# Attention scores from Q and K in two float32r parts, with the products of two heads on two halves of the array's rows

## The chip, the cores and the metric

The kernel runs on all 8 cores of one Trainium2 chip. Each core works alone on its own rows; nothing is exchanged. The time is device microseconds of the slowest core. Half of the cores take the even rows of a sequence and half the odd ones, so the work is the same on each.

## The reference, cut to what matters

One transformer layer over x of shape (4, 1024, 256), 16 heads of 16 columns, and a gated feed-forward of 768 hidden columns with int32 weights.

```python
q = jnp.einsum('bsd,hde->bhse', inputs, W_q) + b_q[None, :, None, :]
k = jnp.einsum('bsd,hde->bhse', inputs, W_k) + b_k[None, :, None, :]
v = jnp.einsum('bsd,hde->bhse', inputs, W_v) + b_v[None, :, None, :]
scores = jnp.einsum('bhse,bhte->bhst', q, k) / math.sqrt(head_dim)
scores = jnp.where(causal[None, None], scores, -jnp.inf)
attn = jax.nn.softmax(scores, axis=-1)
wv = jnp.einsum('bhst,bhte->bshe', attn, v).reshape(inputs.shape[0], seq_len, -1)
return wv @ W_o.T + b_o
...
x = x + _layernorm(attention(_layernorm(x)))
x = x + _layernorm(ffn(_layernorm(x)))      # silu(x wg) * (x wu), times wd
```

## The kernel before, in words

A core owns 512 query rows of one sequence, in two halves X = 0 and 1 of 256 rows. Half 0 sees 512 keys, half 1 sees 1024. A half runs through these tasks, whose names are used below:

- `T`, `KQ`, `V`: transposes of the normalised input, then projections with float32r operands. `KQ X m` makes K (512 columns) and Q (256 columns) of the eight heads of block m.
- `KQ_p0`, `KQ_rest`, `KQ_p1`, `KQ_p2`: Q and K are split into three bfloat16 parts, each the rounding of what the one before left over (ScalarE, VectorE, GpSimd).
- `stack`: DMAs gather six combinations of parts below one another, so that one product over 6 x 16 = 96 partitions gives Q K^T of a head in nearly full precision. `q_stack` and `k_stack` hold them. Three more rows take minus the row maximum (against rows of -1 on the side of K), 99 in all.
- `max0`, `max1`: the product of 128 queries with their keys (line 1259); VectorE reads it out of PSUM, adds the mask and takes the row maximum (line 901). `split`, `turn`, `turn_out`, `shift`: the maxima of a batch of heads are split in three (GpSimd), transposed (TensorE), copied (VectorE) and sent by DMA to rows 96 to 98 of `q_stack`.
- `st`: the same product transposed, keys on partitions, now with the maximum subtracted (line 1279): unit A (256 + 192 + 64 columns of one head), C0 and C1 (2 x 256 each, half 1 only), B (4 x 128 columns of four heads). `exp` on ScalarE follows each (line 1066), a mask on GpSimd (line 797) for A and B.
- `pv`: probabilities times V for four heads, in float32, each head on its own 32 columns of the array (line 1300). `pv_out`, `norm`, `norm_out`, `wvt`: the sum is turned and divided.
- `attn`, `xt`, `gu`, `down`: output projection (line 1326) and feed-forward (line 1189), with layer norms `ln2` to `ln4` between. `w_load`, `w_square`, `w_conv`, `wide`: the int32 weights are loaded, tested and converted.

The order in which each engine runs its tasks comes out of `plan()`: a list scheduler that runs when the kernel is built. It takes each task's cost and predecessors from `tasks()`, and corrections of priority from the table `URGENCY`. Semaphores hold the engines to the data, so a wrong cost changes the order, not the result. PSUM has seven banks that the scheduler hands out, and the eighth is for `pv`.

## Time and profile before

| | before |
|---|---|
| median of 3 runs | 138.57 us (138.45 to 139.09) |
| profiled execution, its own time | 138.3 us |
| its span on the slowest core (core 6) | 136.3 us |
| spans of the 8 cores | 130.9 to 136.3 us |
| TensorE (PE) busy | 118.8 us, 87% |
| VectorE (DVE) busy | 91.5 us, 67% |
| ScalarE (ACT) busy | 83.5 us, 61% |
| GpSimd (POOL) busy | 60.1 us, 44% |

The span runs from the first to the last instruction of the core; 2.0 us of the execution's time lie around it. PE busy counts matmuls whose ends are modelled, and they overlap: how fast PE really goes is read from the distance between the starts of successive groups. PEclk is the granted clock as a share of 2.4 GHz. PEld is the load of the stationary operand, SPq the DMA queue that the sync engine fills.

### The profile page before, as it was taken

Reading aid. Unit: us, or ns where it says so; the run is one execution under the profiler, and the core shown is the slowest. Engines: PE = TensorE matmul, PEld = TensorE weight load, DVE = VectorE, ACT = ScalarE, POOL = GpSimd, SP = SyncE. Lnnn points to the kernel's source line nnn. Section 1 sums busy time; section 2 is a strip of 40 time slices with the busy share of each in tenths; the row PEclk is TensorE's granted clock in tenths of the full one; section 3 lists DMA queues with packets and bytes.
Section 4 is the critical chain, followed back from the end, with each engine's and each line's share of the span. In section 5 each row is a group of like instructions: output and inputs, shape, how many; then the busy total and the mean of one; then the engine's idle time right before and its main releaser. Section 6 shows DMA issues by size and latency. Waiting matters only on the chain.

```text
span 136.3 us, 3232 instructions; the slowest of 8 cores (130.9 to 136.3 us)
## 1 busy us (share of the span) xinstructions
PE 118.8 (87%) x1030; PEld 79.9 (59%) x1030; DVE 91.5 (67%) x272; ACT 83.5 (61%) x171; POOL 60.1 (44%) x156
## 2 busy tenths in 40 slices
PE   2769995599999999989999999999998799899920
PEld 1244992385558565455555545455774589799920
DVE  1578833637696898877799879660065349989963
ACT  3044697234792396299999999797955503656130
POOL 8220574818778066316060160171078125590280
PEclk9976999856999999999999999999999869999998
DMA  3879798530435445978100000000000000000013
GB/s 96 192 213 195 166 223 198 154 87 15 118 103 133 121 107 136 277 152 206 60 5 1 0 6 1 5 1 1 7 0 0 0 5 2 0 5 0 0 38 115
DMA packets 12682, 10.71 MB, mean 79 GB/s; under 512 B 1885, under 2 KB 12602, under 8 KB 12666
## 3 DMA queue, kind: packets, MB, share of 16 engines
q1 hardware_dynamic: 12538, 10.25, 29.7%
q0 software_dynamic: 128, 0.26, 0.8%
q8 instruction: 9, 0.15, 0.5%
q14 instruction: 7, 0.06, 0.2%
HBM read 5.12 MB, written 0.52 MB: 41 GB/s over the span
## 4 chain that ended last, share of the span: by engine, by line
PE 39%; DVE 10%; ACT 7%; issue 5%; POOL 4%; DMA 2%; POOLq 0%; SPq 0%; DVEq 0%; ACTq 0%
PE psum L1189 9%; PE psum L1300 8%; PE psum L1279 6%; ACT probs L1066 6%; PE psum L1259 6%; PE psum L1326 4%; DVE junk L901 2%; PE psum L1178 2%; POOL rstd L738 2%; DMA q_stack<-max_t 2%; DVE stats L835 2%; ACT probs_b L1066 1%; DVE prod L967 1%; DVE half_tanh L961 1%; DVE attn L849 1%
## 5 line engine op out<-in xcount | busy, mean ns | idle before, releaser
L901 DVE CUSTOM_DVE_ANT_0 junk<-psum,mask 128x256 bf16<-128x256 f32 (+1 forms) x64 | 49.2, 818 | 13.0 <-PE psum L1259 12.2
L1066 ACT ACTIVATE probs<-psum 128x512 f32<-128x512 f32 x64 | 34.9, 631 | 4.4 <-PE psum L1279 3.7
L1259 PE MATMUL psum<-k_stack,q_stack 96*128 96x512 bf16 (+1 forms) x96 | 24.8, 357 | 2.0 <-DMA k_stack<-part_k 1.3
L1279 PE MATMUL psum<-q_stack,k_stack 99*128 99x256 bf16 (+3 forms) x192 | 23.4, 247 | 0.8 <-DMA q_stack<-max_t 0.5
L1279 PEld LDWEIGHTS psum<-q_stack,k_stack 99*128 99x128 bf16 x192 | 15.0, 97 | 10.3 <-ACT probs L1066 1.9
L738 POOL TENSOR_TENSOR rstd<-var_eps,neg_half 128x1 f32<-128x1 f32 (+1 forms) x16 | 9.7, 603 | 19.7 <-DVE neg_mean L845 15.3
L1300 PE MATMUL psum<-probs,v_all 128*32 128x256 f32 (+2 forms) x320 | 16.9, 340 | 0.0
L797 POOL TENSOR_SCALAR_AFFINE_SELECT probs<-probs 128x256 f32<-128x256 f32 x24 | 9.2, 415 | 14.2 <-ACT probs L1066 14.2
L1259 PEld LDWEIGHTS psum<-k_stack,q_stack 96*128 96x128 bf16 x96 | 7.5, 99 | 9.0 <-DVE row_max L901 2.8
L1300 PEld LDWEIGHTS psum<-probs,v_all 128*32 128x32 f32 x320 | 9.0, 109 | 6.0 <-issue 2.0
L781 POOL CAST max_part<-row_max 128x4 bf16<-128x4 f32 (+2 forms) x14 | 2.6, 187 | 20.4 <-DVE row_max L901 20.2
L835 DVE BATCH_NORM_STATS2 stats<-psum 128x6 f32<-128x256 f32 x8 | 3.4, 430 | 8.3 <-PE psum L1326 7.4
L1189 PE MATMUL psum<-x_a,w_a 128*128 128x256 f32 x48 | 8.3, 288 | 0.7 <-DVE prod L967 0.7
L1118 ACT ACTIVATE half_tanh<-psum 128x512 f32<-128x512 f32 (+1 forms) x7 | 3.7, 533 | 7.7 <-PE psum L1189 7.7
L1026 ACT ACTIVATE part_k<-psum,bqk_sb 128x512 bf16<-128x512 f32 x4 | 2.7, 687 | 9.2 <-PE psum L1178 9.2
L1189 PE MATMUL psum<-x_b,w_a 128*128 128x256 f32 x48 | 8.1, 284 | 0.0
L1153 PE MATMUL psum<-ident_bf 128*128 128x512 bf16 x14 | 5.9, 577 | 2.5 <-POOL ident_bf L721 2.5
L1189 PEld LDWEIGHTS psum<-x_a,w_a 128*128 128x128 f32 x48 | 6.8, 190 | 1.0 <-DVE prod L967 0.9
L1189 PEld LDWEIGHTS psum<-x_b,w_a 128*128 128x128 f32 x48 | 6.7, 190 | 0.1
L1138 ACT ACTIVATE junk_act<-w_int 128x768 bf16<-128x768 int32 x6 | 5.4, 900 | 1.7 <-DMA w_int<-in_wg 1.7
L1066 ACT ACTIVATE probs_b<-psum 128x512 f32<-128x512 f32 x8 | 4.9, 614 | 2.3 <-PE psum L1279 2.3
L911 DVE COPY max_t<-psum 12x128 bf16<-12x128 bf16 (+2 forms) x14 | 2.9, 209 | 5.1 <-PE psum L1266 5.1
(136 smaller groups left out, 228.9 us busy)
## 6 DMA issues: line engine op xcount, KB each, us to landing
k_stack<-part_k SPq DMA_DIRECT2D x24, 128.0 KB, 2.5
q_stack<-part_q SPq DMA_DIRECT2D x20, 64.0 KB, 2.1
x_in<-in_x_keys SPq DMA_DIRECT2D x4, 256.0 KB, 5.7
w_int<-in_wg SPq DMA_DIRECT2D x4, 192.0 KB, 3.1
w_int<-in_wu SPq DMA_DIRECT2D x4, 192.0 KB, 3.1
w_int<-in_wd SPq DMA_DIRECT2D x6, 128.0 KB, 3.0
x<-in_x_own SPq DMA_DIRECT2D x1, 512.0 KB, 11.7
out<-attn SPq DMA_DIRECT2D x4, 128.0 KB, 1.7
```

The source lines that it names most:

```text
L738: nc.gpsimd.tensor_tensor(rstd[:, X, n, cols], var_eps[:, X, n, cols], neg_half[:, cols], ALU.pow)\
L797: nc.gpsimd.affine_select(out=view, in_=view, compare_op=ALU.is_ge, fill=0.0, base=1, pattern=[[0, GROUP], [2, P // 2]], channel_multiplie ...
L835: nc.vector.bn_stats(stats[:, X, n, t], src).then_inc(stat_done, 1)
L901: nc.vector.tensor_tensor_reduce(out=junk[:, at % 2, 0:n], in0=scores, in1=mask[:, S - n:], scale=1.0, scalar=MASKED, op0=ALU.add, op1=ALU ...
L1066: nc.scalar.activation(prob_unit(X, g, q, hh)[:, 0:columns(X, q)], banks("st", *a)[0][:, 0:columns(X, q)], ACT.Exp, scale=HD ** -0.5)\
L1138: nc.scalar.activation(junk_act[:, k], w_int[:, n, k * HID:(k + 1) * HID], ACT.Square, accum_out=w_square[:, a[0]:a[0] + 1]).then_inc(w_sq ...
L1153: nc.tensor.matmul(psum[:, PV_BANK].rearrange("p (a n) -> p a n", n=P), ident_bf[:], ident_bf[:].rearrange("p (a n) -> p a n", a=1).broadc ...
L1189: return nc.tensor.matmul(dst, l, r, start=start, stop=stop, skip_group_check=True)
L1259: ins = nc.tensor.matmul(bank[half][:, 0:width], q_stack[0:TERM_ROWS, X, h, t * P:(t + 1) * P], k_stack[0:TERM_ROWS, half, h, 0:width], st ...
L1279: ins = nc.tensor.matmul(to[:, at:at + n], k_stack[0:SCORE_ROWS, j // KT, g * GROUP + h, (j % KT) * P:(j % KT + 1) * P], q_stack[0:SCORE_R ...
L1300: ins = nc.tensor.matmul(psum[32 * hh:32 * hh + 32, PV_BANK, first:ROWS_Q], v_all[:, j, h * VC:h * VC + 32], src, start=opens and at == 0, ...
L1326: ins = nc.tensor.matmul(bank[t][:, 0:D], wv[:, k, t * P:(t + 1) * P], wo_sb[:, k], start=False, stop=k == DT - 1)
```

## The change

Q and K are split into two float32r parts instead of three bfloat16 ones, so three combinations of 16 rows are enough: 48 rows, and 50 with the two parts of the maximum. The even heads of a block stand on partitions 0 to 63 and the odd ones on 64 to 127 (the columns of the weights are handed over in that order). The products of two neighbouring heads then use different halves of the rows of the array. `KQ_p1` and `KQ_p2` fall away and `KQ_lo` takes the place of `KQ_rest`. `split` has two operations instead of four, and half 1 has 8 batches of maxima instead of 9. Each stacking step is now two DMAs, one per half of the partitions, and all steps of Q are issued by GpSimd. Unit B writes even heads to one bank and odd heads to another.

In `plan()` a product that follows one of the other row tile within 80 ns joins it in a step, and the matmuls of a step are issued in turn. Costs in `tasks()` are changed (a line or two below), and `URGENCY` has 247 entries instead of 27.

```diff
-PARTS = 3
-Q_TERMS = (0, 0, 0, 1, 1, 2)
-K_TERMS = (0, 1, 2, 0, 1, 0)
+PARTS = 2
+Q_TERMS = (0, 0, 1)
+K_TERMS = (0, 1, 0)
 TERM_ROWS = len(Q_TERMS) * HD
 SCORE_ROWS = TERM_ROWS + PARTS
+ROW_TILES = 2
+ROW_TILE = P // ROW_TILES
...
-               [*(range(h, h + 2) for h in range(0, H - 2, 2)), range(H - 2, H - 1), range(H - 1, H)])
+               [*(range(h, h + 2) for h in range(0, H, 2))])
...
-MAX_LIST = [(X, h, t) for X in range(HALVES) for h in range(H) for t in range(QT)]
+MAX_LIST = [(X, h, t) for X in range(HALVES) for first in range(0, H, ROW_TILES) for t in range(QT) for h in range(first, first + ROW_TILES)]
...
-STACKER = {(0, 0, 1, r): "gpsimd" for r in (0, 1, 2, 5)}
+STACKER = {(X, m, 1, r): "gpsimd" for X in range(HALVES) for m in range(DT) for r in range(len(Q_TERMS))}
...
-        add((f"max{X}_read", *k), "vector", width * 1.045 + 65, max_task(*k), max_task(*MAX_LIST[at - 1], "_read") if at else None,
+        add((f"max{X}_read", *k), "vector", width * 1.045 + 75, max_task(*k), max_task(*MAX_LIST[at - 1], "_read") if at else None,
...
+        if engine == "tensor":
+            single = steps[-1] if steps and len(steps[-1]) == 1 else None
+            if single and paired(k, single[0]) and start <= ended[single[0]] + PAIR_GAP:
+                single.append(k)
+                ns = PAIR_NS
+            else:
+                steps.append([k])
...
-            part_k = sb("part_k", [HALVES, DT, PARTS, KEYS], BF16, early)
+            part_k = sb("part_k", [HALVES, DT, PARTS, KEYS], F32, early)
-        k_stack = sb("k_stack", [HALVES, H, KEYS], BF16)
+        k_stack = sb("k_stack", [HALVES, PAIRS, KEYS], F32)
...
+            rows = slice(tile * ROW_TILE + r, tile * ROW_TILE + TERM_ROWS, len(Q_TERMS))
+            engine.dma_start(stack[rows, X, m * MP:(m + 1) * MP, :],
+                             parts[tile * ROW_TILE:(tile + 1) * ROW_TILE, X, m, part, :])\
...
-                elif kind == "KQ_rest":
+                elif kind == "KQ_lo":
...
-                elif kind == "KQ_p2":
...
-                elif kind == "KQ_p1":
...
-                    nc.gpsimd.tensor_copy(part[0], row_max[:, ring, 0:n]).then_inc(max_split, 1)
...
+                    nc.gpsimd.tensor_copy(part[:, :, 0].bitcast(F32R), whole).then_inc(max_split, 1)
+                    pool.wait_ge(max_split, no * 2 + 1)
+                    nc.gpsimd.tensor_tensor(part[:, :, 1].bitcast(F32R), whole, part[:, :, 0], ALU.subtract).then_inc(max_split, 1)
...
+            def max_products(task):
+
+                kind, X, h, t = task
+                bank, pair, n = open_banks(task), h // ROW_TILES, (X * QT + t + 1) * 2 * P
+                rows = slice(h % ROW_TILES * ROW_TILE, h % ROW_TILES * ROW_TILE + TERM_ROWS)
...
+                return [(bank[half][:, 0:width], q_stack[rows, X, pair, t * P:(t + 1) * P].bitcast(F32R),
+                         k_stack[rows, half, pair, 0:width].bitcast(F32R)) for half, width in enumerate(widths)]
...
+            for step in PE_STEPS:
+                kind, *a = task = step[0]
+                if kind in ("max0", "max1", "st"):
+                    products = [score_products(task) for task in step]
+                    most = max(len(group) for group in products)
+                    for n in range(most):
+                        for group in products:
+                            at = n - most + len(group)
+                            if at >= 0:
+                                ins = nc.tensor.matmul(*group[at], start=True, stop=True)
```

TensorE, from the last transposes ahead of the scores of half 0 to the second `KQ` of the program's middle. Before, `L1259` are score products, `L1228` transposes of `T`, and `L1178` with 128x512 and then 128x256 is `KQ 1 0`:

```order
L1228 MATMUL psum<-ident,x_in 128x128 x4
L1259 MATMUL psum<-k_stack,q_stack 128x256
L1259 MATMUL psum<-k_stack,q_stack 128x512
L1259 MATMUL psum<-k_stack,q_stack 128x256
L1259 MATMUL psum<-k_stack,q_stack 128x512
L1259 MATMUL psum<-k_stack,q_stack 128x256
L1259 MATMUL psum<-k_stack,q_stack 128x512
L1259 MATMUL psum<-k_stack,q_stack 128x256
L1178 MATMUL psum<-hid_a,wp_a 128x512 x2
```

The same stretch now, where `L1321` is a score product, `L1341` a transpose of `T`, `L1371` a `turn` and `L1247` a projection:

```order
L1321 MATMUL psum<-k_stack,q_stack 128x256 x2
L1321 MATMUL psum<-k_stack,q_stack 128x512 x2
L1341 MATMUL psum<-ident,x_in 128x128 x4
L1321 MATMUL psum<-k_stack,q_stack 128x256 x2
L1321 MATMUL psum<-k_stack,q_stack 128x512 x2
L1321 MATMUL psum<-k_stack,q_stack 128x256 x2
L1321 MATMUL psum<-k_stack,q_stack 128x512
L1371 MATMUL psum<-ident,max_part 8x128
L1321 MATMUL psum<-k_stack,q_stack 128x512
L1321 MATMUL psum<-k_stack,q_stack 128x256 x2
L1371 MATMUL psum<-ident,max_part 8x128
L1321 MATMUL psum<-k_stack,q_stack 128x512 x2
```

Seven score products stood ahead of `KQ 1 0`, and now 16 do, with the last transposes and two turns among them. `V 1` has moved too, from the end of half 0 into the middle of half 1.

GpSimd, from the scalars of the second input half on. Before, `L738` and `L742` are the layer norm's scalars, `L655` issues a stacking DMA, `L754` is `T_lo` and `L769` is `KQ_p2`:

```order
L742 TENSOR_TENSOR shift<-neg_mean,rstd 128x2
L655 DMA q_stack<-part_q 16x8x256 x4
L738 TENSOR_TENSOR rstd<-var_eps,neg_half 128x2
L742 TENSOR_TENSOR shift<-neg_mean,rstd 128x2
L754 TENSOR_TENSOR hid_b<-prod,hid_a 128x2x256
L769 TENSOR_TENSOR part_k<-rest_k,part_k 128x512
L769 TENSOR_TENSOR part_q<-rest_q,part_q 128x256
L754 TENSOR_TENSOR hid_b<-prod,hid_a 128x2x256
```

And now, where `L735` issues a stacking DMA, `L824` and `L828` are the scalars, `L840` is `T_lo`, and `L862` and `L864` are a `split`:

```order
L828 TENSOR_TENSOR shift<-neg_mean,rstd 128x2
L735 DMA q_stack<-part_q 16x4x256 x4
L735 DMA q_stack<-part_q 16x4x256 x2
L824 TENSOR_TENSOR rstd<-var_eps,neg_half 128x2
L828 TENSOR_TENSOR shift<-neg_mean,rstd 128x2
L735 DMA q_stack<-part_q 16x4x256 x4
L735 DMA q_stack<-part_q 16x4x256 x2
L840 TENSOR_TENSOR hid_b<-prod,hid_a 128x2x256
L862 CAST max_part<-row_max 128x2x2
L864 TENSOR_TENSOR max_part<-row_max,max_part 128x2x2
L840 TENSOR_TENSOR hid_b<-prod,hid_a 128x2x256
```

Twelve DMA issues now stand ahead of the first `T_lo` of half 1 on this engine, and four did before.

TensorE in the middle of half 1. Before, `L1279` are the `st` products and `L1300` is `pv`:

```order
L1259 MATMUL psum<-k_stack,q_stack 128x512 x2
L1279 MATMUL psum<-q_stack,k_stack 128x256 x4
L1259 MATMUL psum<-k_stack,q_stack 128x512
L1259 MATMUL psum<-k_stack,q_stack 128x256
L1279 MATMUL psum<-q_stack,k_stack 128x256 x2
L1300 MATMUL psum<-probs,v_all 32x256 x8
```

And now, where `L1321` is either kind of score product and `L1390` is `pv`:

```order
L1390 MATMUL psum<-probs,v_all 32x256 x8
L1321 MATMUL psum<-q_stack,k_stack 128x256 x2
L1321 MATMUL psum<-k_stack,q_stack 128x512 x2
L1321 MATMUL psum<-k_stack,q_stack 128x256 x2
L1321 MATMUL psum<-q_stack,k_stack 128x256 x4
L1390 MATMUL psum<-probs,v_all 32x256 x8
```

The rows `128x512 x2` and `128x256 x2` of the second piece are the two halves of the keys for two heads in turn, where one head's two products stood before.

## Rows read from the trace of the kernel before

**Rows 1.** The page: granted TensorE clock in 40 slices of 3.4 us, in tenths.

```profile
PEclk9976999856999999999999999999999869999998
```

**Rows 2.** Windows by stage: busy us of each engine, clock, DMA share, GB/s.

```profile
0.00:24.66 24.66, 17.61 (x79) 11.42 (x79) 12.86 (x38) 13.19 (x26) 11.14 (x29) 0.93 0.77 182
24.66:48.80 24.14, 22.75 (x149) 15.18 (x150) 17.48 (x71) 11.29 (x25) 14.27 (x34) 0.86 0.39 101
48.80:90.40 41.60, 40.56 (x444) 22.28 (x440) 34.25 (x80) 36.79 (x78) 14.86 (x56) 1.00 0.29 77
90.40:101.70 11.30, 11.25 (x144) 7.60 (x148) 3.58 (x14) 8.92 (x18) 3.80 (x12) 1.00 0.01 2
101.70:136.30 34.60, 26.65 (x232) 23.46 (x220) 23.30 (x71) 13.36 (x28) 16.07 (x29) 0.93 0.05 16
```

**Rows 3.** Waits: engine, line, for whom, us in total, times, longest.

```profile
DVE junk L901 <- PE psum L1259: 12.2, 13, 3.0
PE psum L1259 <- DMA k_stack<-part_k: 1.3, 1, 1.3
PE psum L1314 <- DVE too_wide L981: 1.2, 1, 1.2
```

**Rows 4.** Groups by shape: xcount, busy us, mean ns of one, idle before.

```profile
L1259 PE MATMUL psum<-k_stack,q_stack 96*128 96x512 bf16 x64 | 21.6, 394 | 0.8 <-DVE row_max L901 0.5
L1279 PEld LDWEIGHTS psum<-q_stack,k_stack 99*128 99x128 bf16 x192 | 15.0, 97 | 10.3 <-ACT probs L1066 1.9 <-issue 1.8 <-DVE row_max L901 1.2
L1178 PEld LDWEIGHTS psum<-xt_a,wp_b 128*128 128x128 f32 x8 | 1.6, 198 | 0.3
L1138 ACT ACTIVATE junk_act<-w_int 128x768 bf16<-128x768 int32 x6 | 5.4, 900 | 1.7 <-DMA w_int<-in_wg 1.7
```

**Rows 5.** Timeline of PE at the full clock: start, us, group, xcount.

```profile
42.00 0.40 PE L1178 MATMUL psum<-wp_b,hid_a 128*128 128x256 f32 x2
42.23 0.40 PE L1178 MATMUL psum<-wp_a,hid_a 128*128 128x256 f32 x2
...
89.31 0.60 PE L1259 MATMUL psum<-k_stack,q_stack 96*128 96x512 bf16 x2
89.75 1.31 PE L1279 MATMUL psum<-q_stack,k_stack 99*128 99x256 bf16 x8
...
92.80 0.43 PE L1300 MATMUL psum<-probs_b,v_all 128*32 128x128 f32 x8
93.16 0.39 PE L1279 MATMUL psum<-q_stack,k_stack 99*128 99x256 bf16 x2
...
94.50 1.05 PE L1279 MATMUL psum<-q_stack,k_stack 99*128 99x256 bf16 x9
95.48 1.07 PE L1300 MATMUL psum<-probs,v_all 128*32 128x256 f32 x16
96.48 0.83 PE L1279 MATMUL psum<-q_stack,k_stack 99*128 99x256 bf16 x7
...
97.90 1.99 PE L1326 MATMUL psum<-wo_sb,wv 128*128 128x256 f32 x8
99.73 0.82 PE L1279 MATMUL psum<-q_stack,k_stack 99*128 99x128 bf16 x8
```

**Rows 6.** Timeline of the start, all engines: start, us, group.

```profile
14.70 3.86 SPq L655 DMA_DIRECT2D k_stack<-part_k  x5
...
16.15 1.83 POOL L655 DMA_DIRECT2D q_stack<-part_q  x3 [0.84 <-ACT part_q L1026]
...
17.38 0.69 DVE L883 TENSOR_TENSOR part_k<-rest_k,part_k 128x512 bf16<-128x512 f32 x1 [0.93 <-ACT part_k L1044]
...
24.66 1.26 PE L1259 MATMUL psum<-k_stack,q_stack 96*128 96x256 bf16 x7 [1.25 <-DMA k_stack<-part_k]
```

**Rows 7.** Timeline of VectorE: the last read of a row maximum.

```profile
90.31 1.22 DVE L901 CUSTOM_DVE_ANT_0 junk<-psum,mask 128x1024 bf16<-128x1024 f32 x1
```

More of the change, by code:

```diff
@@ L244, in tasks @@
         two = BATCHES[no - 2] if no >= 2 else None
-        add(("split", X, b), "gpsimd", 950, max_task(*last, "_read"), two and ("turn", *two))
-        add(("turn", X, b), "tensor", 60, ("split", X, b), ("turn", *BATCHES[no - 1]) if no else None)
+        add(("split", X, b), "gpsimd", 500, max_task(*last, "_read"), two and ("turn", *two))
+        add(("turn", X, b), "tensor", 75, ("split", X, b), ("turn", *BATCHES[no - 1]) if no else None)
         add(("turn_out", X, b), "vector", 130, ("turn", X, b), two and ("shifted", *two))
@@ L400, in plan @@
         if k[0] in RING:
[L401 removed]
+            own = range(first, first + ring_of(k)[0])
             bank[k], before[k] = first, [held[n] for n in own if held[n]]
@@ L617, in prob_unit, with shifts_loaded @@
             return probs_b[:, GROUP_LIST.index((X, g)) % 2] if q == "B" else probs[:, QUAD_LIST.index((X, g, q)) % QUADS, hh]
+        def shifts_loaded(no):
+            return 16 * sum(len(row_tiles_of(*BATCHES[n])) for n in range(no % 2, no + 1, 2))
         def columns(X, q):
@@ L1025, in _ @@
                     act.wait_ge(*full("KQ", X, m, part=side))
-                    nc.scalar.activation(parts[:, X, m, 0], banks("KQ", X, m)[side][:, 0:width], ACT.Identity, bias=bqk_sb[:, 1 - side, m:m + 1])\
+                    nc.scalar.activation(parts[:, X, m, 0].bitcast(F32R), banks("KQ", X, m)[side][:, 0:width], ACT.Identity, bias=bqk_sb[:, 1 - side, m:m + 1])\
                       .then_inc(p0_done, 1)
```

343 lines of the change are left out of this document (183 added, 160 removed), and 14 rows, old and new, of the table URGENCY.

## The prediction, made before the changed kernel was run

> **What bounds the kernel now.** I read the windows by stage first [rows 2]. The span falls into five stretches: the start, up to the first score product at 24.66 us; half 0 of the attention, to 48.80; half 1, to its last row maximum at 90.40 [rows 2, 7]; what is left of half 1, to 101.70; and the output projection with the feed-forward. In the three attention stretches together (77.0 us) PE is busy 22.75 + 40.56 + 11.25 = 74.6 us, DVE 55.3, ACT 57.0, POOL 32.9. In half 1 PE has 1.0 us free of 41.6. Second, the waits [rows 3]: the longest of DVE is the one for the score products of line 1259, 12.2 us in 13 times. So the engine that reads the maxima waits for PE, and PE waits for little. Third, the granted clock [rows 1]: full in half 1, and 0.5 and 0.6 in the two slices from 27 to 34 us, after PE had stood idle ahead of the first products. Fourth, the starts of successive groups at the full clock, as these tell PE's real pace [rows 5].
>
> So PE bounds the attention. DVE is next: its reads and copies in the first two stretches are 17.48 + 34.25 = 51.7 us of 65.7, a floor that no saving on PE gets below.
>
> **What PE pays per product, before.** Two score products of 512 columns take 89.75 - 89.31 = 0.44 us [rows 5], 0.22 each, or 0.11 for 256 columns. Units A and C of `st` are 512 columns too, 0.22. Two float32r products of 256 columns take 42.23 - 42.00 = 0.23 us, 0.115 each [rows 5]: float32r streams a column at nearly the rate of bfloat16. Its load of the stationary operand is slower, 198 ns against 97 [rows 4], and since such pairs follow each 0.115 us, a load can hold up the next by at most 0.115.
>
> **Are products on two halves of the rows really side by side?** No row shows it for rows of the array. For columns one does: `pv`'s 16 matmuls of 256 columns in float32, on four column tiles, take 96.48 - 95.48 = 1.00 us, 0.063 each, and the full-width float32 ones of line 1326 take (99.73 - 97.90)/8 = 0.23 each [rows 5]. Four tiles give 3.7 times the pace. I take it that two row tiles give twice, when PE gets them one after the other. The end on the other side is that they give nothing.
>
> **The sum, term by term.**
>
> Start. Before the first product PE waits for stacking DMAs [rows 3, 6]; the last ones need the third part, which DVE makes from 17.38 us. The new split ends with `KQ_lo`, which stands where `KQ_rest` did, so the last part is there some 2 us sooner. SP has 6 issues of the first block instead of 8, at 3.86/5 = 0.77 us or less each. Against it, GpSimd issues 6 for Q at 1.83/3 = 0.61 us from 16.15 on, so the last leaves at about 19.8. PE gets `KQ 0 1` and `V 0` meanwhile. I take 2.0 us off (0 to 3.5).
>
> Score products. By the order, 22 of the 64 `max` tasks stand in 11 pairs: two of 256 columns, two of 512, five of 768, two of 1024. Each saves one member: 2 x 0.11 + 2 x 0.22 + 5 x 0.33 + 2 x 0.44 = 3.2 us. Of the `st` units, 40 stand in 20 pairs; the ten made of C units save 0.22 each, 2.2 us. The ten with an A unit hold a short product (192 and 64 columns) behind a load: three loads at 0.115 are 0.35 for two heads instead of 0.44, 0.09 each, 0.9 us. The 14 single A units pay up to 0.35 - 0.22 = 0.13 each, 1.8 us more, if each load is waited for. The eight B units (0.23 against 0.22) change nothing. Together 6.3 - 1.8 = 4.5 us off. The ends are 7.6 off (no load waited for, 20 x 0.22 for the `st` pairs and 3.2 for the others) and 6.1 on: no two products side by side, 32 A units at 0.13 and eight B units at 4 x 0.115 - 0.22 = 0.24 more.
>
> Changes of shape. A `pv` of 1024 instruction columns takes 1.00 us and one of 256 takes 93.16 - 92.80 = 0.36 [rows 5]; the line through both leaves 0.15 us that belongs to no column. The nine `st` matmuls ahead of it make four units, 0.88 us, and take 0.98. So a passage from full-width products to tiles and back costs about 0.25 us, 0.12 for each change. Between the first score product and the last there were 38 changes, all around `pv`. Now the score products themselves are tiles, and each `turn`, `norm`, `wvt`, `KQ` and `V` between them is a change as well: 73. If the new ones cost as much, that is 35 x 0.12 = 4.2 us. Many lie in half 0, where PE has slack for them or waits for a read. I take half, 2.1 us on (0 to 4.2). The Trainium skill (TensorEngine Tiling (Array Packing), section Tiling Modes, Key Properties) says that a change of tiling mode, not of the tile alone, drains the engine. By that rule the whole 4.2 is paid; if the drain belongs to column tiles only, nothing is. The gap around `pv` agrees with it as far as it goes.
>
> ScalarE. The four `KQ_p1` of half 1 go, and the six `w_square` (5.4 us busy, [rows 4]), which now run in half 1 where ACT is 36.8 of 41.6 us busy, move to half 0, where it is 11.3 of 24.1. ACT was not what PE waited for most, so I take 1.0 us off (0 to 4).
>
> `V 1` (24 products, 2.8 us) moves from half 0 to half 1: no gain, no loss. GpSimd loses six splits of a third part and half of each `split`, and gains 20 issues at 0.61, 12 us in all; that stands beside POOL's 14.3 us busy of 24.1 in half 0. The stacks of half 1 are needed only after 32 reads of half 0, so I cost it at nothing; if that cover is gone it holds the first maxima of half 1.
>
> Tail. `wide` moves out of the tail, where PE waited 1.2 us for it [rows 3], and `attn 0` comes a few units sooner, so its layer norm is out of the way sooner. I take 1.0 off (0 to 2). The rest is the same work in the same order.
>
> The sum: -2.0 - 4.5 + 2.1 - 1.0 - 1.0 = -6.4 us on the profiled execution's 138.3, which is 131.9. That execution lies 0.3 us under the median shown, and I forecast for the median **131.9 us**. DVE's floor is kept: its two stretches shrink from 65.7 to about 62, above 51.7.
>
> **Rivals.**
>
> 1. Side by side is not what happens. The load of the second stationary operand, or the product itself, waits for the first. For it: the 0.115 us of float32r may be the pace of its loads. Against it: the 3.7 times of `pv`, loads included. Then PE gets 6.1 us more instead of 4.5 less, in stretches where it has 2.4 us free of 77: -2.0 + 6.1 + 2.1 - 1.0 - 1.0 = +4.2, 142.5 us. It decides from the point where the pairs give back less than the 1.8 + 2.1 us that single A units and changes of shape cost. This is the case on the slower side. The Trainium skill (TensorE: Matmul & The Clock Gate, section Weight-path perf modes) has it that fast loading of weights is only for types other than float32; [rows 4] agree with 198 ns against 97 for the same 128 columns, and it speaks for this rival.
>
> 2. The changes of shape are all paid, and single products gain nothing: 2.1 us more and the C pairs' gain half lost: about 135.5 us. For it: the row of `pv`. Against: slack in half 0.
>
> 3. PE is relieved, but something else sets the pace: GpSimd's issues come late for half 1, or DVE and ACT wait for each other over seven banks. Then only the start, half 0's share and the tail remain: about 135 us. For it: DVE and ACT are at 82% and 88% of half 1. Against: DVE's longest wait is PE.
>
> 4. More than forecast: also neighbours outside the pairs run side by side, 15 of them in `max0`, and DVE is fed without a break. The 12.2 us of waiting fall to 3: about 125.5 us.
>
> **Chances.** The forecast (128.5 to 134.5) 0.47; rival 1: 0.15; rivals 2 and 3 together 0.23, still below 137.9 nearly always; rival 4, with all below 128.5: 0.15. A difference of 0.5%, 0.7 us, is about what can be told from no change here. Faster 0.80, same 0.04, slower 0.16. The range leaves out the lowest few of rival 4 and most of rival 1: 125.5 to 139.5 us.
>
> **What would show each step.** Start: the first score product near 22.5 us instead of 24.66. Pairs: two matmuls of 512 columns of neighbouring heads starting within some 0.05 us, and the groups of a C pair 0.22 apart, not 0.44. Loads: an A unit at 0.22 or 0.35. Changes: the time between the last score product and a `turn` or `norm`. PE's busy share in half 1 should fall below 0.95, and the wait of DVE for score products below 12.2 us. The forecast is wrong if pairs start 0.2 us apart or more (rival 1), or if PE is clearly below 0.9 and the stage is as long as before (rival 3).

## The result: 168.6 us, a fifth slower

The changed kernel takes 168.64 us (median of 4 runs, 166.17 to 170.2) against 138.75 us for the kernel before beside it (138.45 to 139.09). In some executions the cores of one die have a lower clock and the time is longer, so the ratio, and every median from here on of which nothing else is said, is over the executions without it: 167.1 us here (166.17 and 168.0), a ratio of 1.204 with a 95% interval of 1.195 to 1.214. The forecast was 131.9 us, with a range of 125.5 to 139.5, so it was wrong in sign and in size.

The profiled execution took 166.17 us, and its slowest core (core 1) spans 164.3 us. The page of the kernel after shows a clock that the forecast left out. Its row of granted clocks (40 slices of 4.1 us, in tenths) answers to [rows 1]:

```profile
PEclk9999955586569655555559999597555996999995
```

The kernel before has two slices at 5 and 6 in the attention. The kernel after has them, or lower than full, in 20 of the 26 slices from 20 us to 127 us, where its attention ends. Windows by the same stages as [rows 2], cut at the same events (the first score product, just after the second read of half 1 begins, just after the last read begins, and as the last 32 products of `pv` begin) (columns: window, then PE, PEld, DVE, ACT and POOL busy with their counts, granted clock, DMA share, GB/s):

```profile
0.00:23.91 23.91, 15.85 (x75) 10.60 (x76) 12.12 (x37) 10.60 (x20) 13.99 (x35) 0.93 0.81 191
23.91:50.87 26.96, 25.92 (x122) 17.85 (x123) 18.40 (x73) 13.06 (x28) 11.68 (x27) 0.61 0.72 175
50.87:111.79 60.92, 57.41 (x477) 38.16 (x477) 34.75 (x77) 34.66 (x70) 14.12 (x40) 0.72 0.07 15
111.79:130.50 18.71, 17.74 (x151) 11.32 (x155) 3.97 (x15) 9.97 (x20) 5.02 (x15) 0.64 0.01 2
130.50:164.30 33.80, 26.50 (x224) 23.44 (x212) 23.66 (x70) 13.06 (x28) 15.07 (x25) 0.90 0.05 17
```

This shows where the time went. Half 1 up to its last maximum took 41.60 us and takes 60.92. The rest of the attention took 11.30 and takes 18.71. Half 0 took 24.14 and takes 26.96. Start and tail did not get longer. In half 1 the clock was 1.00 and is 0.72, while DVE and ACT do no more work than they did (34.75 and 34.66 us busy, 34.25 and 36.79 before). PE is busy for 57.41 of the 60.92 us, so it still bounds, and it is slower. The waits, answering to [rows 3] (engine, line, for whom, us in total, times, longest):

```profile
DVE junk L976 <- PE psum L1321: 34.3, 19, 8.2
ACT probs L1137 <- PE psum L1321: 15.2, 14, 4.5
PE psum L1321 <- DMA q_stack<-part_q: 5.3, 1, 5.3
```

DVE waits 34.3 us for score products, where it waited 12.2. The groups by shape, answering to [rows 4] (count, busy us, mean ns of one, idle before):

```profile
L1321 PE MATMUL psum<-k_stack,q_stack 48*128 48x512 f32 x64 | 27.9, 603 | 2.8 <-ACT probs L1137 1.2 <-DVE too_wide L1056 0.9 <-DVE max_t L986 0.7
L1321 PEld LDWEIGHTS psum<-q_stack,k_stack 50*128 50x128 f32 x192 | 25.4, 251 | 11.0 <-ACT probs L1137 3.3 <-issue 3.2 <-DVE row_max L976 1.5
L1207 ACT ACTIVATE junk_act<-w_int 128x768 bf16<-128x768 int32 x6 | 5.0, 841 | 10.1 <-DMA w_int<-in_wg 6.7 <-DMA w_int<-in_wd 3.4
```

A score product of 512 columns went from 394 to 603 ns, and a load of its stationary operand from 97 to 251. The timeline of PE (start, us, group, count) answers to [rows 5]:

```profile
92.23 0.62 PE L1321 MATMUL psum<-k_stack,q_stack 48*128 48x512 f32 x4 [0.49 <-ACT probs L1137]
92.66 0.66 PE L1321 MATMUL psum<-q_stack,k_stack 50*128 50x256 f32 x7
...
102.63 1.91 PE L1390 MATMUL psum<-probs,v_all 128*32 128x256 f32 x24
104.47 0.85 PE L1321 MATMUL psum<-q_stack,k_stack 50*128 50x256 f32 x5
...
108.44 1.07 PE L1390 MATMUL psum<-probs,v_all 128*32 128x256 f32 x16
109.44 0.39 PE L1321 MATMUL psum<-q_stack,k_stack 50*128 50x256 f32 x1
```

At full clock four products of two heads (the group of x4 is listed under one shape) are through in 92.66 - 92.23 = 0.43 us, and a `pv` takes 109.44 - 108.44 = 1.00 us, both as forecast. A `pv` at half clock (x24, the same columns in more pieces) takes 104.47 - 102.63 = 1.84 us, with no edit made to it. The start answers to [rows 6], and the last row is that of [rows 7]:

```profile
12.02 8.58 SPq L735 DMA_DIRECT2D k_stack<-part_k  x12
13.46 3.28 POOL L735 DMA_DIRECT2D q_stack<-part_q  x6 [0.25 <-ACT part_q L1101]
...
13.87 0.47 DVE L955 SCALAR_TENSOR_TENSOR part_q<-psum,bqk_sb,part_q 128x256 fp32r<-128x256 f32 x1
...
23.91 1.13 PE L1321 MATMUL psum<-k_stack,q_stack 48*128 48x256 f32 x4 [5.26 <-DMA q_stack<-part_q]
...
111.70 1.20 DVE L976 CUSTOM_DVE_ANT_0 junk<-psum,mask 128x1024 bf16<-128x1024 f32 x1
```

The last part of the first block is made by 14.3 us (18.4 before), and its six DMAs of Q are issued by 16.7. But PE then stands idle for 5.26 us for the last of them, and starts at 23.91. Up to 25 us such a DMA of GpSimd takes 6.9 us in the median from issue to landing, and took 3.6 before.

### The profile page after: what moved, and what is told of

The parts are those of the page before. It is cut to its first block, busy times and chain, and to the rows that moved or that the text cites. A ratio compares the mean times of both kernels' runs of the same rounds, so it can differ in the third digit from the quotient of the medians.

```text
span 164.3 us, 3243 instructions; the slowest of 8 cores (155.6 to 164.3 us)
## 1 busy us (share of the span) xinstructions
PE 143.4 (87%) x1029; PEld 101.4 (62%) x1029; DVE 92.9 (57%) x270; ACT 81.3 (50%) x163; POOL 59.9 (36%) x140
## 4 chain that ended last, share of the span: by engine, by line
PE 57%; DVE 16%; DMA 10%; ACT 6%; issue 6%; POOL 4%; DVEq 0%; ACTq 0%; POOLq 0%
PE psum L1321 25%; PE psum L1390 12%; PE psum L1247 5%; PE psum L1258 5%; DMA q_stack<-part_q 5%; PE psum L1416 4%; DMA w_int<-in_wg 4%; DVE stats L912 3%; ACT probs L1137 3%; DVE junk L976 2%; DMA x_in<-in_x_keys 2%; POOL q_stack L735 2%; PE psum L1398 1%; DVE moments L916 1%; POOL rstd L824 1%
## 5 line engine op out<-in xcount | busy, mean ns | idle before, releaser
L976 DVE CUSTOM_DVE_ANT_0 junk<-psum,mask 128x256 bf16<-128x256 f32 (+3 forms) x64 | 49.7, 821 | 35.2 <-PE psum L1321 34.3
L1137 ACT ACTIVATE probs<-psum 128x512 f32<-128x512 f32 x64 | 34.6, 600 | 15.6 <-PE psum L1321 15.2
L1321 PE MATMUL psum<-k_stack,q_stack 48*128 48x512 f32 (+1 forms) x96 | 32.6, 542 | 8.3 <-DMA q_stack<-part_q 5.3
L1321 PE MATMUL psum<-q_stack,k_stack 50*128 50x256 f32 (+3 forms) x192 | 30.7, 357 | 2.3 <-ACT raw_q L1108 1.0
L1321 PEld LDWEIGHTS psum<-q_stack,k_stack 50*128 50x128 f32 x192 | 25.4, 251 | 11.0 <-ACT probs L1137 3.3
L1321 PEld LDWEIGHTS psum<-k_stack,q_stack 48*128 48x128 f32 x96 | 16.6, 254 | 13.8 <-issue 7.7
L1390 PE MATMUL psum<-probs,v_all 128*32 128x256 f32 (+2 forms) x320 | 22.0, 420 | 0.0
L824 POOL TENSOR_TENSOR rstd<-var_eps,neg_half 128x1 f32<-128x1 f32 (+1 forms) x16 | 9.5, 597 | 28.3 <-DVE neg_mean L922 23.9
L1390 PEld LDWEIGHTS psum<-probs,v_all 128*32 128x32 f32 x320 | 10.8, 132 | 9.0 <-issue 5.1
L735 POOL DMA_DIRECT2D q_stack<-part_q x24 | 12.4, 524 | 7.7 <-ACT part_q L1101 7.7
L862 POOL CAST max_part<-row_max 128x4 fp32r<-128x4 f32 (+1 forms) x13 | 2.4, 187 | 27.7 <-DVE row_max L976 27.6
L1207 ACT ACTIVATE junk_act<-w_int 128x768 bf16<-128x768 int32 x6 | 5.0, 841 | 10.1 <-DMA w_int<-in_wg 6.7
L912 DVE BATCH_NORM_STATS2 stats<-psum 128x6 f32<-128x256 f32 x8 | 3.4, 429 | 11.3 <-PE psum L1416 10.6
L1145 ACT ACTIVATE num<-psum 128x256 f32<-128x256 f32 x8 | 3.1, 390 | 13.0 <-PE psum L1390 13.0
L986 DVE COPY max_t<-psum 8x128 f32<-8x128 f32 (+1 forms) x13 | 3.4, 275 | 7.1 <-PE psum L1371 7.1
L874 POOL TENSOR_SCALAR_AFFINE_SELECT probs_b<-probs_b 128x256 f32<-128x256 f32 x8 | 3.3, 414 | 10.5 <-ACT probs_b L1137 10.5
```

Source lines behind the costliest of these rows:

```text
L735: engine.dma_start(stack[rows, X, m * MP:(m + 1) * MP, :], parts[tile * ROW_TILE:(tile + 1) * ROW_TILE, X, m, part, :])\
L824: nc.gpsimd.tensor_tensor(rstd[:, X, n, cols], var_eps[:, X, n, cols], neg_half[:, cols], ALU.pow)\
L874: nc.gpsimd.affine_select(out=view, in_=view, compare_op=ALU.is_ge, fill=0.0, base=1, pattern=[[0, GROUP], [2, P // 2]], channel_multiplie ...
L912: nc.vector.bn_stats(stats[:, X, n, t], src).then_inc(stat_done, 1)
L976: nc.vector.tensor_tensor_reduce(out=junk[:, at % 2, 0:n], in0=scores, in1=mask[:, S - n:], scale=1.0, scalar=MASKED, op0=ALU.add, op1=ALU ...
L1137: nc.scalar.activation(target, scores, ACT.Exp, scale=HD ** -0.5).then_inc(exp_done, 1)
```

## The experiments

The kernel before, measured beside each of them, was at 137.1 to 139.1 us, and at 141.1 in its single run beside `probe_rows`, `before_48rows`, `after_single` and `after_fill`. Differences of 1 to 2 us between runs are not read. Many groups have only one or two executions to go by, and those are named.

### 1. TensorE alone: is it rows, type, or side by side?

Matmuls alone, nothing to wait for:

```
for n in range(56): matmul(psum[:, n % 4 * 2], full_b[0:48, w(n)], full_b[0:48, m(n)])
for n in range(112): half = n % 2 * 64
    matmul(psum[:, n % 8], full_b[half:half + 48, w(n)], full_b[half:half + 48, m(n)])
```

> No part of the layer is computed: TensorE alone runs dense stretches of 512-column products on random data, each between stretches of 42 full-array bfloat16 ones: 96 rows bfloat16; 48 rows on one half; 48 rows on both halves in turn, bfloat16 and float32r; 64 rows on both halves, all random, then with 16 of the 64 rows zero; 128 rows float32r; 48 rows float32r on one half; float32 on four column tiles; then short products. Theory 1 (the clock follows how many rows of the array work): half clock, 0.43 us a product, in the stretches with 48 rows on one half, full clock with 96 and 128 rows. Theory 2 (the clock falls only when TensorE idles): full clock, 0.22 us a product, in all stretches, as none has gaps. Theory 3 (float32r is the cause): half clock in the float32r stretches with 128 rows too. Two halves in turn: 0.11 us a product if they run side by side, 0.22 if not. Short float32r products of 64 columns: 0.12 us each if the load of the stationary operand sets the pace, 0.03 to 0.06 if not.

The groups by line (count, busy us, mean ns of one): 96 rows in bf16, 48 rows on one half in bf16, on both halves in turn in bf16 and in float32r, and 48 rows on one half in float32r.

```profile
L71 PE MATMUL psum<-full_b 96*128 96x512 bf16 x56 | 12.3, 379 | 0.0
L77 PE MATMUL psum<-full_b 48*128 48x512 bf16 x56 | 18.1, 502 | 0.0
L83 PE MATMUL psum<-full_b 48*128 48x512 bf16 x112 | 12.3, 376 | 0.0
L89 PE MATMUL psum<-full_r 48*128 48x512 f32 x112 | 13.0, 388 | 0.0
L113 PE MATMUL psum<-full_r 48*128 48x512 f32 x56 | 21.4, 566 | 0.0
```

Both halves in turn do twice the products in the time of one: two row tiles are side by side, in float32r too (13.0 us for 112). And 48 rows on one half, with no gap between products, lost the clock: it is full for the first 6 us of the stretch and half for the other 12. The engine was never idle there, and all eight cores show it. Type is not the cause of that, since bf16 lost it as well, and float32r on all 128 rows kept it (56 products in 13.1 us).

### 2. The kernel before, on 48 rows

```
- q_stack[0:TERM_ROWS, ...], k_stack[0:TERM_ROWS, ...]   # and 0:SCORE_ROWS for st
+ q_stack[0:48, ...], k_stack[0:48, ...]
```

> The kernel before, with one edit: the score products read rows 0 to 47 of the stacks instead of 0 to 95 and 0 to 98, so half of the combinations and the subtraction of the maximum are left out. Order, types, waits and columns are the same. Theory 1 (rows): the granted clock in half 1 falls from 1.00 to 0.5 or 0.7, and the time rises to 150 to 165 us. Theories 2 and 3 (idle time, float32r or changes of shape): clock and time as before, 138 to 141 us, as products take the same columns; changes of shape are as in the changed kernel, so if these alone cost much it is 142 to 145 us at the full clock.

Measured: 177.2, 177.9 and 178.5 us, each with some cores worse off than others, and more than the 150 to 165 expected. This one edit, in bf16, in the old order and with less work in it, gives a larger loss than the whole change, whose slowest execution took 170.2. Within the profiled execution, where all cores run the same program, the span goes with the clock: core 1 kept .826 and took 150.4 us, core 0 had .696 and took 175.1. Two rows of its page:

```profile
PEclk9999975585597555555555555555555599999999
...
L1259 PE MATMUL psum<-k_stack,q_stack 48*128 48x512 bf16 (+1 forms) x96 | 36.5, 496 | 0.9 <-issue 0.5
```

and a window of core 0, in which PE is busy without a break, at half clock:

```profile
60.00:130.00 70.00, 70.00 (x437) 31.60 (x435) 31.03 (x71) 38.08 (x74) 12.86 (x49) 0.50 0.09 26
```

### 3. Pairs off, and a filler

`after_single` switches the planner's pairing off. `after_fill` puts a full-array bf16 product of up to 256 columns (an identity) ahead of each score step.

```
- if single and paired(k, single[0]) and start <= ended[single[0]] + PAIR_GAP:
+ if False and single and paired(k, single[0]) and start <= ended[single[0]] + PAIR_GAP:
```

> The changed kernel with the planner's pairing off, so two heads' products are never issued in turn and the plan reckons with each alone. Theory 1 (rows): half clock in the middle as in the changed kernel, 160 to 172 us. Theory 2 (the pairs leave TensorE idle, and that lowers the clock): clock mean over 0.9 and under 150 us.

> The changed kernel with a product of all 128 rows and up to 256 columns (bfloat16 identity) ahead of each of the 105 steps of score products, into the bank that the step then overwrites: some 11 us more of TensorE at the full clock, and two more changes of shape a step. Theory 1: the clock comes back to 0.9 or more, and the time falls from 168 to 140 to 152 us in spite of the added work. Theory 2: the same, more weakly, as gaps are filled. Theory 3 (float32r or changes of shape cost the time): no gain in clock, 175 us or more.

Measured: 171.0, 171.3 and 175.5 us without pairs. The clocks of its profiled execution are .77 to .84, near the changed kernel's .76 to .82, so idle time left by the pairs is not the main cause. The changed kernel's own slower executions took 169.3 and 170.2 us, so what pairs are worth at 48 rows can't be read from this. With the filler 208.32 us in a single execution, clock .71 to .755. I had expected the clock back, and it did not come. The filler adds 105 products and 210 changes of shape, so that run refutes my expectation without telling why. It decides nothing further.

### 4. How many rows?

The kernel before on 64, 65 and 80 rows (64 is a row tile, 65 is not), and the dense stretches again with other rows.

```
- q_stack[0:TERM_ROWS, ...], k_stack[0:TERM_ROWS, ...]
+ q_stack[0:65, ...], k_stack[0:65, ...]        # 0:64 and 0:80 in the other two
```

> The kernel before with its score products on rows 0 to 64 (it leaves out the last two of six combinations and the subtraction of the maximum): one row too many for a row tile, so TensorE has no change of shape that the kernel before has not. Theory A (rows at work set the clock): as slow as with 48 rows or close to it, 160 to 178 us, clock .70 to .85. Rival B (row tiles, or the changes to and from them): 138 to 141 us and a clock over .93.

> The kernel before with its score products on rows 0 to 63 (it leaves out two of six combinations and the subtraction of the maximum): a row tile, one row fewer than the run beside it. Theory A: within 3 us of the run with 65 rows. Rival B: 20 to 35 us slower than the run with 65 rows.

> The kernel before with its score products on rows 0 to 79 (it leaves out the last of six combinations and the subtraction of the maximum), no row tile. Theory A: between 139 and 160 us, clock .85 or over. Rival B: 138 to 141 us.

> Not the attention program: TensorE products alone, 512 columns each and nothing to wait for, every stretch behind 42 full products that bring the granted clock back to full. Stretches: bf16 rows 0:32, 0:64, 0:65, 0:80, then all 128 rows with rows 48 to 127 zero, then 48 rows in turn with 128 rows (40 of each), then 48-row products of 256 columns on both halves with a 128-row one behind each two (80 and 40), then rows 0:48 again. Theory A (the clock falls when few rows of the array are at work): 32 and 64 rows lose the clock (.3 us each or more), 48 rows again, 80 rows keep it (.216), 65 rows go with 64 within a few per cent, since one row makes no difference; the zero rows show whether it is rows addressed or data. Rival B (a product in a row tile, up to 64 rows, is what loses it): 64 loses the clock and 65 keeps it. Cost of a change of shape at full clock: the stretch of 48 rows in turn with 128 rows takes 40 x .43 = 17.3 us if a change costs nothing, 27 us if each of 80 costs the .12 that I forecast.

> TensorE products alone, bf16, 512 columns, each stretch behind 42 full products: rows 0:50, 0:52, 0:56, 0:60, 0:62, then rows 64:112 alone, then 48 rows with the halves in turn by fours (80 products), then 128 rows with 64 columns of weights. Theory A: somewhere between 48 and 64 rows the granted clock stops falling; 50 rows, the score products' own count with the maximum, fall as 48 do, rows 64:112 fall as 0:48 do, and the blocks of four are near one half alone and fall. Rival (48 rows lose the clock for another reason than their number, such as 48 not filling whole groups of 32): 50 to 62 rows all lose it.

Measured: 64 rows 142.1 us (one execution; two others 146.1 and 152.2), 65 rows 140.5 (one execution), 80 rows 139.7, and 138.6 for the kernel before beside them. The granted clocks on the pages of 64, 65 and 80 rows, in this order:

```profile
PEclk9999999555995999999999999999999757999996
```

```profile
PEclk9999999655896899999999999999999959999999
```

```profile
PEclk9999999655896899999999999999999959999995
```

Theory A, as I wrote it for the 65-row run, missed: I expected 160 to 178 us. The row tile itself is not the cause either, since 64 rows in a tile took 142.1 us and 65 rows without one 140.5, as far as this scattered run can tell. Between 48 and 64 rows lies nearly all of it. Dense stretches of the second and third run of TensorE alone (rows 0:64, 0:65, 0:50, and 64:112):

```profile
L70 PE MATMUL psum<-full_b 64*128 64x512 bf16 x56 | 12.3, 376 | 0.0
L75 PE MATMUL psum<-full_b 65*128 65x512 bf16 x56 | 12.3, 379 | 0.0
```

```profile
L65 PE MATMUL psum<-full_b 50*128 50x512 bf16 x56 | 12.3, 376 | 0.0
L90 PE MATMUL psum<-full_b 48*128 48x512 bf16 x56 | 18.3, 507 | 0.0
```

Fifty rows kept the clock for their 12 us and 48 did not, on either half (48 rows fell after some 6 us). The 128 rows of which 80 hold zeros kept it too (12.2 us for 56). So in these stretches it goes by the rows that an instruction addresses, not by what is in them. Expectations that missed: 64 rows in the second run and 50 rows in the third were to lose the clock and kept it, and so did 48 rows with the halves in turn by fours (80 products in 8.8 us, 0.11 each, so the halves overlap even then).

The second run also prices a change of shape at full clock, by products of 48 rows and of 128 in turn:

```profile
139.39 0.39 PE L90 MATMUL psum<-full_b 48*128 48x512 bf16 x1
139.71 0.39 PE L91 MATMUL psum<-full_b 128*128 128x512 bf16 x1
140.03 0.39 PE L90 MATMUL psum<-full_b 48*128 48x512 bf16 x1
```

They are 0.32 us apart instead of 0.216, so a change costs 0.104 us.

### 5. The changed kernel on 64 and on 128 rows

For 64 rows the terms stand on rows 16 to 63 of each half, with zeros in Q below them, so the output is the same. For 128 rows every product takes both halves (it adds the scores of two heads) and nothing is paired.

```
- rows = slice(h % ROW_TILES * ROW_TILE, h % ROW_TILES * ROW_TILE + TERM_ROWS)
+ rows = slice(h % ROW_TILES * ROW_TILE, (h % ROW_TILES + 1) * ROW_TILE)   # 128: slice(0, P)
```

> The changed kernel with each head's 48 rows of terms moved to rows 16 to 63 of its half, the two rows of the maximum on rows 0 and 1, and rows 2 to 15 zero in Q and minus one in K, so that every score product addresses all 64 rows of its half; same products, pairs and order, same output. Theory A (a row tile with 48 rows addressed is what loses the clock, one with 64 is not): clock over .92 and 128 to 138 us, 30 us faster than the changed kernel. Rival (the clock falls with rows that carry data, or through the order and the waits of the changed kernel): 160 to 172 us, clock .76 to .85. It fills the added rows by one memset of VectorE and one copy of ScalarE at the start, where both wait for x, and four in the wait for the first score product; if the start grows, by under 2 us.

> The same with 64 rows a head, but the planner pairs no two products, so no two halves run side by side. Theory A: the clock stays over .9, since one half alone with 64 rows kept it in the dense test, and the run is 2 to 6 us slower than with pairs (the 3.2 us of the maxima's pairs and part of the C and A units that I forecast). Rival (it is the halves side by side that keep the clock): clock under .88 and 15 us or more slower.

> The run with 64 rows a head and no pairs, but every score product on all 128 rows, so that it adds the scores of both heads of a pair (wrong scores, one product a head as before: the count and the columns of the products are those of the run without pairs). No row tile is left, so no change of shape with the score products. Theory A, widened (the granted clock follows how much of the array is addressed for how much of the time; products of two heads side by side finish in half the time and leave TensorE idle behind VectorE): clock over .92 on all cores, 130 to 140 us. Rival (float32r parts, the planner's other order, the start 1.4 us later, or the waits of the changed kernel lose the clock, whatever the rows): clock .80 to .86 and 155 to 168 us as without pairs.

Measured: 64 rows 160.5 us (160.3 and 160.7), clock .81 to .91; without pairs 167.4 (166.1 to 168.6), clock .80 to .87; 128 rows 162.3 (161.0 to 162.6, where I expected 130 to 140), clock .89 to .95. The clocks of 64 and of 128 rows, from their pages:

```profile
PEclk9999995557759955555556999959999999999995
```

```profile
PEclk9986995599999555899999999999999999956995
```

Sixty-four rows give back 167.1 - 160.5 = 6.6 us and not the 30 I expected. Dense products of 64 rows kept the clock, and so did, nearly, the old kernel on 64 rows (.91 to .935 in the execution of 142.1 us), but the changed kernel on 64 rows does not. What in it takes the clock there is not shown. And 128 rows give the clock nearly back without giving the time back, so the clock is one cause and there is at least a second. Without pairs the run with 64 rows is 167.4 - 160.5 = 6.9 us slower, where I expected 2 to 6, and its clock under .9. The planner also orders that run anew. The timeline of PE at full clock (the kernel before in bf16, core 5, then the run with 128 rows in float32r, core 6, just behind the products of the bias, where no load had run for 0.44 us):

```profile
70.93 0.60 PE L1259 MATMUL psum<-k_stack,q_stack 96*128 96x512 bf16 x2
71.37 0.49 PE L1279 MATMUL psum<-q_stack,k_stack 99*128 99x256 bf16 x3
```

```profile
84.83 0.73 PE L1323 MATMUL psum<-k_stack,q_stack 128*128 128x512 f32 x2
85.40 0.45 PE L1323 MATMUL psum<-q_stack,k_stack 128*128 128x128 f32 x3
```

Two products take 0.44 us before, and 0.57 us here.

### 6. Is it the float32r load?

TensorE alone, with waits:

```
pe.wait_ge(tick, base[0])        # VectorE's answer to the product before
nc.tensor.matmul(psum[:, n % 8], full_r[0:128, w(n)], full_r[0:128, m(n)]).then_inc(tock, 1)
```

and the whole kernel with bf16 operands in the same order, at 128, 64 and 48 rows:

```
+ def high(part):
+     return part.rearrange("p (n one) -> p n one", one=1).bitcast(BF16)[:, :, 1]
- return (st_products if task[0] == "st" else max_products)(task)
+ return [(to, high(w), high(moving)) for to, w, moving in (...)(task)]
```

> TensorE products alone on all 128 rows, each stretch behind 28 full products. In turn for 512 columns (24 products), 256 (40) and 128 (60): bf16 without waits, bf16 with a wait that is already met ahead of each product, float32r without, float32r with. Then 24 bf16 and 24 float32r products of 512 columns that each wait for VectorE, then bf16 operands read at every second element, 60 of 128 columns and 24 of 512. Theory B (a float32r load of the stationary operand that stands behind a wait is not covered by the product ahead): met waits cost bf16 nothing, and float32r with waits .33 a product of 512 columns against .23 without; 128 columns .11 each in float32r without waits against .055 in bf16. Weaker form of B: only waits that are really waited for expose it; then the met waits cost nothing in either, and the stretches behind VectorE differ by .1 a product. Rival (it is not the load): float32r and bf16 differ by less than .03 a product wherever a wait stands.

> The run with 128 rows, but each score product reads the upper half of each number of the stacks as bf16 (every second element; it leaves the lower bits out), with the order and the count of products as they were. Theory B: 12 to 20 us faster than the 162.5 us of the float32r run, 142 to 150 us, since some 136 steps wait and pay about .1 us each and the short products of the C and A units .055 each. Rival (the planner's order and the later start are what is slow): under 4 us faster. If reading every second element is slow in itself, the stretches of the other run show it.

> The run with 64 rows a head and pairs, with the same bf16 operands (it leaves the lower bits out). Theory B alone: 12 us or more faster than the 161.3 us of the float32r run. But less time at work on TensorE may lower the granted clock further: then it is under 6 us faster and the clock below .87. That tells whether the two causes add up.

> The changed kernel as it is, 48 rows a head, but its score products read the upper half of each number of the stacks as bf16 (it leaves the lower bits out). If clock and load add up as separate costs (7 and 11 us), it comes out near 157 us, with a clock of .76 to .84. If half the clock hides the load (both are slow together, at either type) the gain is under 5 us: 164 us or more. If less work on TensorE pulls the clock down further, it is no faster than the changed kernel and its clock is below .76.

A wait that is already met costs nothing in either type (0.227 us a product in float32r, with or without). A wait that is really waited for (timeline, two products behind VectorE in bf16, two in float32r):

```profile
162.55 0.39 PE L138 MATMUL psum<-full_b 128*128 128x512 bf16 x1 [0.20 <-DVE tiny L51]
163.13 0.39 PE L138 MATMUL psum<-full_b 128*128 128x512 bf16 x1 [0.19 <-DVE tiny L51]
...
172.43 0.50 PE L146 MATMUL psum<-full_r 128*128 128x512 f32 x1 [0.19 <-DVE tiny L51]
173.12 0.50 PE L146 MATMUL psum<-full_r 128*128 128x512 f32 x1 [0.19 <-DVE tiny L51]
```

The bf16 product recurs after 0.58 us, the float32r one after 0.69: 0.11 us more, of which the slower stream is 0.227 - 0.216 = 0.01 and the load, which nothing covers, the rest. Short products pay it without a wait (128 columns, 60 in a row, bf16 and float32r):

```profile
L114 PE MATMUL psum<-full_b 128*128 128x128 bf16 x60 | 3.5, 219 | 0.0
L125 PE MATMUL psum<-full_r 128*128 128x128 f32 x60 | 7.0, 277 | 0.0
```

That is 0.056 us a product against 0.111 to 0.114.

The same waits show that rows are not all there is to the clock. Every product behind VectorE addresses the whole array, and in float32r the clock falls to half on all eight cores, after 6 to 9 products. In bf16 it holds on cores 2 to 5 and falls on the other four, on core 0 after six (start, us, group):

```profile
154.77 0.39 PE L138 MATMUL psum<-full_b 128*128 128x512 bf16 x1 [0.19 <-DVE tiny L51]
155.35 0.61 PE L138 MATMUL psum<-full_b 128*128 128x512 bf16 x1 [0.20 <-DVE tiny L51]
156.15 0.61 PE L138 MATMUL psum<-full_b 128*128 128x512 bf16 x1 [0.19 <-DVE tiny L51]
```

So few rows without a gap lose the clock, and all rows with short waits can lose it too.

Reading every second element costs almost nothing (0.057 and 0.225 us a product of 128 and 512 columns in bf16), so the runs of the whole kernel measure the type (medians in us; at 48 and 64 rows of two executions each, at 64 rows in bf16 of one, the other three being 150.1 to 150.3):

| rows a head | float32r | bf16 operands | difference |
|---|---|---|---|
| 48, paired | 167.1 | 155.8 | 11.3 |
| 64, paired | 160.5 | 147.7 | 12.8 |
| 128, not paired | 162.3 | 155.3 | 7.0 |

At 48 and 64 rows the two causes add up, within what so few executions tell: rows 6.6 us in float32r and 8.1 in bf16, type 11.3 and 12.8. The difference by type holds all that goes with it: the load, the slower stream and some of the clock (.75 to .83 in float32r and .80 to .86 in bf16 at 48 rows). How it divides is not shown. At 128 rows I expected at least 12 and got 7.0. The order there is another one (nothing paired, planned anew), and why it gains less I have not shown.

### 7. V back in half 0

```
+ ("V", 1): 60000,
```

> The run with 64 rows and bf16 operands, with one more entry in the planner's table, which puts V of half 1 (24 products, 2.9 us) and the bias product behind it into half 0, where the kernel before had them. Theory C (these 4.5 us stand uncovered in the middle of half 1): the 16 reads from the 48th to the 64th maximum take 20 to 22 us instead of 24 to 25, and the run is 2 to 5 us faster than 150.1 us. Rival (the rest is in no single step: changes of shape, the half clock in half 0 and the waits of a tight order): within 1.5 us of it, or slower.

Measured: 157.4 us (156.9 and 157.9), 9.7 us slower than 147.7 instead of 2 to 5 faster, so the forecast of theory C missed. But the clock changed as well. From the 48th to the 64th read of a maximum the run without this entry had a clock of 1.00 on core 4, and this one had .77 there. That stretch took 27.5 us without V in it, and 26.7 with V in it. The kernel before takes 21.3 to 21.4 us for the same reads. In the run without the entry V and the bias products stand inside (core 4):

```profile
72.08 0.51 PE L1249 MATMUL psum<-wp_a,hid_a 128*128 128x256 f32 x2
...
76.00 1.02 PE L1337 MATMUL psum<-wo_sb,bv_sb 128*1 128x256 f32 x4
```

V takes until 74.93 and the bias until 77.47, together some 4.3 us of the 5.4 that the stretch is longer. So the placement is not refuted as a cause; the run says only that the planner moves much else when V moves, and that it pays more for it.

## Why the prediction was wrong, step by step

**What bounds the kernel now** held: PE bounds the attention. The step that failed is the third reading of that part. It read a clock of 0.5 and 0.6 in two slices [rows 1], put it behind the idle time ahead of them, and gave the clock no term, no rival and no end of the range for the changed kernel. The runs showed a clock of .72 in half 1 instead of 1.00. Idle time alone does not govern it: 48-row products without any gap lost it (experiment 1), and so did the old kernel on 48 rows with PE 70.0 us busy of 70. The change took the score products from 96 and 99 rows addressed to 48 and 50. Which of them lose the clock in the changed kernel is not shown: in dense stretches 50 rows kept it, and so did 48 on both halves in turn. The Trainium skill (TensorE: Matmul & The Clock Gate, section Part 1: The HAM clock gate) says that how busy PE has been releases or throttles its clock, and warns of gaps; the trace differs where busy is taken as not idle, for PE was not idle in either of these runs. Short waits do matter beside the rows, as the full-array products of experiment 6 show. The signs that the forecast named would not have told: the busy share of PE in half 1 did fall, to 57.41 / 60.92 = 0.94, and the pairs did run side by side.

**Score products, side by side**: right as a mechanism. Four products of two heads take 0.43 us, 112 on both halves take 12.3. Rival 1 (not side by side, 142.5 us) is refuted, though it stood on the right side. The 6.9 us at 64 rows are near the 6.3 forecast, but by some luck: the forecast was for the full clock, and that run had neither the clock nor the same order. At 48 rows the difference can't be read.

**Loads**: the term that was mis-sized. I put the uncovered float32r load at up to 0.115 us, rightly, but charged it to 14 single A units, 1.8 us. TensorE alone shows it behind a product that really waits (0.10 us), and on short products. By the table the type carries 11 to 13 us with pairs. The count of waiting steps was never made: there are 64 maxima and 72 units of scores, of which the order pairs some.

**Changes of shape**: 0.12 us forecast, 0.104 measured at full clock. At that price the 35 new ones would be 3.6 us (an estimate), inside the forecast's 0 to 4.2. How much of it was paid is not shown separately.

**Start**: forecast 2.0 us off and a first product near 22.5. It came at 23.91 instead of 24.66. The split did end earlier, and the last of the six DMAs of Q left by 16.7 instead of the 19.8 forecast, but it needed until 23.7 to land, and I had timed them only up to their issue.

**V 1, priced at nothing**: open. Moving it back made things worse, at a lower clock; with it in half 1 it stands in a stretch that is 5.4 us longer. **ScalarE, tail**: the tail took 34.60 us and takes 33.80, 0.8 off, near the forecast's 1.0. ScalarE shows no gain while it waits 15.2 us for PE. The forecast moved `w_square` into half 0 as free room, but there it stands 10.1 us for its DMAs (1.7 before, [rows 4]). PE was busy in that time, so no cost of it is shown.

Put together: 167.1 less 6.6 for rows and 12.8 for type is 147.7, against 137.1 for the kernel before beside it. The last 10 us or so are open. In that run PE's clock is still .88 to .90, below the kernel before, and the 16 reads from the 48th to the 64th maximum take 26.7 us on core 4 at the full clock, where the kernel before needs 21.3 to 21.4. PE is busy there for 23.4 of the 26.7 us. V and the bias (4.3 in that stretch), changes of shape (3.6) and an order planned for other costs are candidates. Only the V placement was tried, and that test was not a clean one.

No experiment beats the kernel before. Its 96 bf16 rows on the whole array run half 1 at a clock of 1.00, with 0.22 us a product.

## What to carry to other kernels

Price a split of the array by three things, not one: what runs side by side, how many rows each instruction then addresses, and what the granted clock does with that. Where the operand changes to a type with a slower load of the stationary operand, count the steps that really wait and the short products, since each can pay the load uncovered. And when the page shows one slice of half clock before, make the loss of the clock a rival of its own, with `pv` and everything else on PE at double price.

## What the runs showed of the hardware

- Dense bf16 products of 512 columns kept the full clock with 50, 52, 56, 60, 62, 64, 65, 80, 96 and 128 rows addressed (12.3 us for 56 of them), and lost it with 32 and 48 on one half (18 us and more). Forty-eight rows on both halves in turn kept it (112 in 12.3 us). Zeros in the rows changed nothing.
- The changed kernel did not keep it with 64 rows (clock .81 to .91) and mostly did with 128 (.89 to .95). The kernel before did with 64 rows, nearly (.91 to .935).
- Full-array products before which PE stood idle 0.19 us each for VectorE fell to half clock on all eight cores in float32r (one each 0.69 us), and on four of eight in bf16 (one each 0.58 us). I have no explanation for the difference between cores.
- A float32r product behind a wait costs 0.11 us more than a bf16 one, 0.10 of it by the load. The Trainium skill (TensorE: Matmul & The Clock Gate, section Weight-path perf modes) has fast weight loading only for types other than float32; the pace of 0.111 to 0.114 against 0.056 us for 128 columns agrees.
- A change between a 48-row tile and the whole array costs 0.104 us at full clock, in either direction.
